# The first norm's factor moved behind the routing, tokens centred in a product, the last FFN unit in halves, and a new order

**Trace summary.** The page is one execution under the profiler, slowest core; times in us unless marked ns, Lnnn a source line. Parts: engine busy times, 40 slices in busy tenths (PEclk is TensorE's granted clock), DMA queues, the critical chain, the costliest instruction groups (busy, mean ns, idle before and its releaser), DMA issues.

```text
span 218.5 us, 3627 instructions
## 1 busy us (share of the span) xinstructions
PE 203.1 (93%) x1075; PEld 163.4 (75%) x1075; DVE 168.5 (77%) x543; ACT 169.0 (77%) x404; POOL 96.2 (44%) x142
## 2 busy tenths in 40 slices
PE   7799999999998997969999799989999999999992
PEld 6479989898877765866878587758777888888870
DVE  2675957969898997799997689746899587777783
ACT  2788887778674585898877789898976989999960
POOL 3658789899931895021036956971412000000000
PEclk9999999999999999999999999999999999999998
DMA  4696024443000000000014201100000514100001
GB/s 130 193 185 206 26 83 144 114 124 101 7 0 0 1 3 0 1 0 0 3 36 159 98 4 48 48 0 0 3 0 0 156 54 133 50 27 21 0 0 51
DMA packets 15353, 12.07 MB, mean 55 GB/s; under 512 B 1694, under 2 KB 12246, under 8 KB 15334
## 3 DMA queue, kind: packets, MB, share of 16 engines
q1 hardware_dynamic: 15334, 11.84, 18.7%
HBM read 11.28 MB, written 0.56 MB: 54 GB/s over the span
## 4 chain that ended last, share of the span: by engine, by line
PE 61%; DVE 17%; POOL 7%; ACT 6%; issue 3%; SPq 2%; DMA 2%; DVEq 0%; POOLq 0%
PE PS L1415 17%; PE PS L1134 7%; PE PS L1135 6%; PE PS L1136 6%; PE PS L1129 4%; PE PS L1260 4%; POOL q L493 4%; PE PS L1235 3%; DMA c_tok<-in_ctx 2%; PE PS L1252 2%; PE PS L1253 2%; DVE E L833 2%; PE PS L1270 1%; PE PS L1220 1%; PE PS L1364 1%
## 5 line engine op out<-in xcount | busy, mean ns | idle before, releaser
L1016 DVE TENSOR_TENSOR hl<-c_tok,hh 128x512 fp32r<-128x512 f32 x64 | 45.3, 710 | 15.4 <-ACT c_tok L700 14.2
L697 ACT ACTIVATE hh<-PS,vec 128x512 fp32r<-128x512 f32 x64 | 44.2, 691 | 11.8 <-PE PS L1136 7.4
L700 ACT ACTIVATE c_tok<-PS,vec 128x512 f32<-128x512 f32 x64 | 43.9, 686 | 0.5 <-DVE hl L1016 0.5
L1415 PE MATMUL PS<-hh,w2h 128*128 128x512 f32 x64 | 27.0, 421 | 1.0 <-DVE hl L1016 1.0
L473 POOL TENSOR_TENSOR rs<-ve,neg_half 128x2 f32<-128x2 f32 x12 | 9.9, 824 | 38.4 <-DVE ve L900 38.4
L1134 PE MATMUL PS<-xh,w1h 128*128 128x512 f32 x64 | 26.2, 410 | 0.4 <-ACT c_tok L700 0.4
L1135 PE MATMUL PS<-xl,w1h 128*128 128x512 f32 x64 | 25.3, 395 | 0.0
L1415 PE MATMUL PS<-hh,w2l 128*128 128x512 f32 x64 | 25.3, 395 | 0.0
L1136 PE MATMUL PS<-xh,w1l 128*128 128x512 f32 x64 | 25.3, 395 | 0.0
L1415 PE MATMUL PS<-hl,w2h 128*128 128x512 f32 x64 | 25.1, 392 | 0.0
L1415 PEld LDWEIGHTS PS<-hh,w2h 128*128 128x128 f32 x64 | 12.0, 188 | 5.8 <-DVE hl L1016 3.3
(11 more groups left out here) (238 smaller groups left out, 534.1 us busy)
## 6 DMA issues: line engine op xcount, KB each, us to landing
wbc<-gates_dram SPq DMA_DIRECT2D x16, 256.0 KB, 3.3
w1r<-in_L_ffn_W SPq DMA_DIRECT2D x8, 256.0 KB, 2.6
w2r<-in_L_ffn_W SPq DMA_DIRECT2D x8, 256.0 KB, 2.9
x_tok<-in_x SPq DMA_DIRECT2D x2, 256.0 KB, 3.7
c_tok<-in_ctx SPq DMA_DIRECT2D x2, 256.0 KB, 4.1
late<-in_L_xattn_Wo SPq DMA_DIRECT2D x1, 512.0 KB, 6.0
wbc<-in_L_ffn_We SPq DMA_DIRECT2D x1, 512.0 KB, 6.3
out_x<-pn_tok SPq DMA_DIRECT2D x1, 256.0 KB, 2.7
```

The source lines that it names most:

```text
L697: act.activation(hh[n % NH][:, :], up_bank(n), ACT.Gelu, bias=b)
L700: act.activation(hx[n % 2], up_bank(n), ACT.Gelu, bias=b).then_inc(gelu_ready, 1)
L1016: dve.tensor_tensor(hl[n % NH][:, :], hx[n % 2], hh[n % NH][:, :].bitcast(f32), ALU.subtract).then_inc(hl_ready, 1)
L1415: last = pe.matmul(down_bank(k), w[:, e, c, :], x[n % NH][:, :], start=start, stop=stop)
```

**Timings so far.**

| | before |
|---|---|
| time, median of 3 | 220.87 us (219.92 to 220.92) |
| profiled execution | 220.31 us, span 218.5 us |
| TensorE busy | 203.1 us, 93% of the span |
| VectorE busy | 168.5 us, 77% |
| ScalarE busy | 169.0 us, 77% |
| GpSimd busy | 96.2 us, 44% |
| chain that ended last | TensorE 61%, VectorE 17%, GpSimd 7%, ScalarE 6% |
| GpSimd mask comparisons (L493) in that chain | 4% |

**Reference program.**

```python
x = x + tanh(g_xattn[0]) * slot_attention(layernorm(x), ctx)
xn = layernorm(x)                                 # "first norm": (x - m) / sqrt(v + 1e-5)
logits = einsum('btd,ed->bte', xn, gate_w)
top_val, top_idx = top_k(logits, 2)
top_w = softmax(top_val)
y_all = einsum('btd,edm->btem', xn, We)
x = x + tanh(g_ffn[0]) * sum(take_along_axis(y_all, top_idx[..., None], 2) * top_w[..., None], 2)
x = x + tanh(g_xattn[1]) * attention(layernorm(x), ctx, ctx)
x = x + tanh(g_ffn[1]) * moe_ffn(layernorm(x))    # gelu(xn @ W1[e] + b1) @ W2[e] + b2, top 2 of 8
```

**Patch.**

1. The product that turns the slots back into tokens has a centring matrix (identity minus 1/128) in place of the identity, and one more column for the mean. GpSimd takes the mean off the input tokens ahead of it, so the sum is centred; the mean is kept in `m1` and added back with the experts.
2. The first norm's factor is not applied to the tokens. The centred tokens themselves are transposed and multiplied, and the factor goes into the tanh of the routing and into the gates. The variance's power is taken of 4(v + eps), so the factor comes with its half.
3. The route masks are one comparison on VectorE for a sequence, where GpSimd had a copy and four small comparisons; GpSimd weighs them with two operations behind it.
4. The last of the 64 units goes through Gelu, subtraction, down product and gating in two halves of 256 columns. The last expert's sums lie in two banks, so the down products of its other three units are halved too.
5. All five lists are in a new order: among others the weights of the experts are split at other places, sequences 2 and 3 come in another turn, and the steps of the first half's norms move.

```diff
+        center = sb("center", [P, P + 1])
...
+            pool.wait_ge(id_ready, 1)
+            pool.tensor_scalar(center[:, 0:P], ident[:, :], 1.0 / D, None, ALU.subtract).then_inc(center_ready, 1)
+            pool.memset(center[:, P:P + 1], 1.0 / D).then_inc(center_ready, 1)
...
+            def center_tokens(s):
+
+                pool.wait_ge(dve_done[s], DVE_AT["first_norm"])
+                for t in range(MT * s, MT * s + MT):
+                    last = pool.tensor_scalar(x_tok[:, t, :], x_tok[:, t, :], mv[:, 0, t, 0:1], None, ALU.subtract)
+                last.then_inc(pool_done[s], 1)
...
+            def route_scale(s):
+
+                pool.wait_ge(tg_ready, 1)
+                pool.wait_ge(pool_done[s], POOL_AT["rstd", 1])
+                pool.tensor_scalar(hr[:, tiles(s)], rs[:, 1, tiles(s)], tg[:, 2:3], None, ALU.mult).then_inc(pool_done[s], 1)
...
-            def route_masks(s):
-                pool.wait_ge(dve_done[s], DVE_AT["ix"])
-                pool.wait_ge(half_tg_ready, 2)
-                pool.tensor_copy(ixf[:, tiles(s), :], ix[:, tiles(s), :]).then_inc(pool_done[s], 1)
-                pool.wait_ge(pool_done[s], POOL_AT["ixf"])
-                for q, n in ((q1, 0), (q2, 1)):
-                    for t in range(MT * s, MT * s + MT):
-                        last = pool.tensor_scalar(q[:, t, :], iota8[:, :], ixf[:, t, n:n + 1], half_tg[:, 2:3], ALU.is_equal, ALU.mult)
-                    last.then_inc(pool_done[s], 1)
-                pool.wait_ge(pool_done[s], POOL_AT["q2"])
-                pool.tensor_tensor(gw1[:, tiles(s), :], q2[:, tiles(s), :], q1[:, tiles(s), :], ALU.subtract).then_inc(pool_done[s], 1)
+            def route_weights(s):
+
+                pool.wait_ge(act_done[s], ACT_AT["tanh"])
+                pool.wait_ge(pool_done[s], POOL_AT["scale"])
+                pool.tensor_tensor(gt[:, tiles(s)], hr[:, tiles(s)], td[:, tiles(s)], ALU.mult).then_inc(pool_done[s], 1)
+                pool.wait_ge(pool_done[s], POOL_AT["gt"])
+                pool.tensor_tensor(w12[:, tiles(s), 0], hr[:, tiles(s)], gt[:, tiles(s)], ALU.subtract).then_inc(pool_done[s], 1)
+                pool.tensor_tensor(w12[:, tiles(s), 1], hr[:, tiles(s)], gt[:, tiles(s)], ALU.add).then_inc(pool_done[s], 1)
+
+            def route_gates(s):
+                w = w12[:, tiles(s), :].rearrange("p t (n a) -> p t n a", a=1).to_broadcast([P, MT, 2, NE])
+                pool.wait_ge(dve_done[s], DVE_AT["masks"])
+                pool.wait_ge(pool_done[s], POOL_AT["wb"])
+                pool.tensor_tensor(q12[:, tiles(s), :, :], q12[:, tiles(s), :, :], w, ALU.mult).then_inc(pool_done[s], 1)
+                pool.wait_ge(pool_done[s], POOL_AT["weighed"])
                 pool.tensor_tensor(gw0[:, tiles(s), :], q1[:, tiles(s), :], q2[:, tiles(s), :], ALU.add).then_inc(pool_done[s], 1)
-
-            def route_gates(s):
-
-                pool.wait_ge(act_done[s], ACT_AT["tanh"])
-                pool.wait_ge(pool_done[s], POOL_AT["qd"])
-                pool.tensor_tensor(gw1[:, tiles(s), :], gw1[:, tiles(s), :], over(td[:, tiles(s)], NE), ALU.mult).then_inc(pool_done[s], 1)
-                pool.wait_ge(pool_done[s], POOL_AT["qt"])
-                pool.tensor_tensor(gw0[:, tiles(s), :], gw0[:, tiles(s), :], gw1[:, tiles(s), :], ALU.add).then_inc(pool_done[s], 1)
...
             def route_tanh(s):
+                act.wait_ge(pool_done[s], POOL_AT["rstd", 1])
                 act.wait_ge(dve_done[s], DVE_AT["dl"])
-                act.activation(td[:, tiles(s)], dl[:, tiles(s)], ACT.Tanh, scale=0.5).then_inc(act_done[s], 1)
+                for t in range(MT * s, MT * s + MT):
+                    last = act.activation(td[:, t:t + 1], dl[:, t:t + 1], ACT.Tanh, scale=rs[:, 1, t:t + 1])
+                last.then_inc(act_done[s], 1)
...
+            def gelu_half(c):
+
+                n = 2 * UNITS - 1
+                b = vec[:, R_B1 + NC * NE - 1:R_B1 + NC * NE]
+                act.wait_ge(w1_ps, n + 1)
+                act.wait_ge(h_used, n - NH + 1)
+                act.wait_ge(hl_ready, n - 1)
+                act.activation(hh[n % NH][:, half(c)], up_bank(n)[:, half(c)], ACT.Gelu, bias=b)
+                act.activation(hx[n % 2][:, half(c)], up_bank(n)[:, half(c)], ACT.Gelu, bias=b).then_inc(last_gelu, 1)
...
             def add_slots(s):
                 dve.wait_ge(half_tg_ready, 2)
                 dve.wait_ge(pe_done[s], PE_AT["slot_tokens"])
-                dve.scalar_tensor_tensor(x_tok[:, tiles(s), :], tiled(GB(s)[:, 0:S]), half_tg[:, 0:1], x_tok[:, tiles(s), :],
+                dve.wait_ge(pool_done[s], POOL_AT["centered"])
+                sums = GB(s)[:, 0:MT * (D + 1)].rearrange("p (t c) -> p t c", c=D + 1)
+                dve.scalar_tensor_tensor(x_tok[:, tiles(s), :], sums[:, :, 0:D], half_tg[:, 0:1], x_tok[:, tiles(s), :],
+                                         ALU.mult, ALU.add).then_inc(dve_done[s], 1)
+                dve.scalar_tensor_tensor(m1[:, tiles(s)], sums[:, :, D], half_tg[:, 0:1], mv[:, 0, tiles(s), 0],
                                          ALU.mult, ALU.add).then_inc(dve_done[s], 1)
 
             def norm_stats(s, k):
...
-                dve.tensor_scalar_add(ve[:, k, tiles(s)], mv[:, k, tiles(s), 1], LN_EPS).then_inc(dve_done[s], 1)
+                a = 4.0 if k == 1 else 1.0
+                dve.tensor_scalar(ve[:, k, tiles(s)], mv[:, k, tiles(s), 1], a, a * LN_EPS, ALU.mult, ALU.add).then_inc(dve_done[s], 1)
...
+            def route_masks(s):
+
+                best = ix[:, tiles(s), 0:2].rearrange("p t (n a) -> p t n a", a=1).to_broadcast([P, MT, 2, NE])
+                each = iota8[:, :].rearrange("p (t n e) -> p t n e", t=1, n=1).to_broadcast([P, MT, 2, NE])
+                dve.wait_ge(consts, 4)
+                dve.wait_ge(dve_done[s], DVE_AT["ix"])
+                dve.tensor_tensor(q12[:, tiles(s), :, :], best, each, ALU.is_equal).then_inc(dve_done[s], 1)
...
-                dve.tensor_scalar(odd_acc[:, t, :], y[1], w[1], None, ALU.mult).then_inc(dve_done[s], 1)
+                dve.tensor_scalar(odd_acc[:, t, :], y[1], w[1], m1[:, t:t + 1], ALU.mult, ALU.add).then_inc(dve_done[s], 1)
...
+            def gelu_low_half(c):
+                n = 2 * UNITS - 1
+                dve.wait_ge(last_gelu, c + 1)
+                dve.tensor_tensor(hl[n % NH][:, half(c)], hx[n % 2][:, half(c)], hh[n % NH][:, half(c)].bitcast(f32),
+                                  ALU.subtract).then_inc(last_low, 1)
...
-                w = slice(c * S, (c + 1) * S)
-                dve.wait_ge(h_used, NC * (k + 1))
+                w = half(c)
+                dve.wait_ge(last_down, c + 1)
                 dve.wait_ge(ld_gates[k % NG], 16 * (k // NG + 1))
                 if c == 0:
                     dve.wait_ge(lT_ps[0], 1)
-                dve.scalar_tensor_tensor(yg[1][:, w], down_bank(k)[:, w], vec[:, R_B2 + NE - 1:R_B2 + NE], wbc[:, k % NG, w],
+                dve.scalar_tensor_tensor(yg[1][:, w], last_down_bank(c), vec[:, R_B2 + NE - 1:R_B2 + NE], wbc[:, k % NG, w],
                                          ALU.add, ALU.mult).then_inc(last_gated, 1)
 
...
             def slot_tokens(s):
                 pe.wait_ge(dve_done[s], DVE_AT["slots", ITERS])
-                transposes(GB(s), lambda j: slots[:, (MT * s + j) * P:(MT * s + j + 1) * P], MT).then_inc(pe_done[s], 1)
+                pe.wait_ge(center_ready, 2)
+                for j in range(MT):
+                    last = pe.matmul(GB(s)[:, j * (D + 1):(j + 1) * (D + 1)], slots[:, (MT * s + j) * P:(MT * s + j + 1) * P],
+                                     center[:, :], start=True, stop=True)
+                last.then_inc(pe_done[s], 1)
...
             def norm_columns(s, k):
-                pe.wait_ge(act_done[s], ACT_AT["norm", k])
-                pe.wait_ge(dve_done[s], DVE_AT["norm", k])
+
                 if k == 1:
                     pe.wait_ge(act_done[s], ACT_AT["attn_keys"])
-                transposes(SC(s), lambda j: xn_tok[:, MT * s + j, :], MT).then_inc(pe_done[s], 1)
+                    pe.wait_ge(dve_done[s], DVE_AT["x1"])
+                else:
+                    pe.wait_ge(act_done[s], ACT_AT["norm", k])
+                    pe.wait_ge(dve_done[s], DVE_AT["norm", k])
+                src = x_tok if k == 1 else xn_tok
+                transposes(SC(s), lambda j: src[:, MT * s + j, :], MT).then_inc(pe_done[s], 1)
 
             def parts(s, j):
...
-                for w, x, start, stop in ((w2h, hh, c == 0, False), (w2h, hl, False, False), (w2l, hh, False, c == NC - 1)):
-                    last = pe.matmul(down_bank(k), w[:, e, c, :], x[n % NH][:, :], start=start, stop=stop)
+                parts = ((w2h, hh, c == 0, False), (w2h, hl, False, False), (w2l, hh, False, c == NC - 1))
+                if k == 2 * NE - 1:
+                    for q in range(2):
+                        for w, x, start, stop in parts:
```

(162 more changed lines are left out.)

177 lines of the change are left out of this document (50 added, 127 removed).

**Effect.** Faster: a run takes 3.0% less time than it did.

The changed kernel takes 213.74 us, the median of four runs (212.9 to 214.7), against 220.89 us; the ratio is 0.970, 95% interval 0.964 to 0.976. A few executions of a kernel fall in a slower state (226.61 us in one of the four of the kernel before), and every ratio here leaves these out.

A forecast was written before the change was run, and what follows sets the result against it. TensorE bounds most of the kernel, so only its idle time can be won: 2.3 us for the routing, 0.4 us for the halves, 0.3 us for the order. 220.9 - 3.0 = 217.9 us, between 215.3 and 220.6.

The forecast's parts named there:

- the worth of the order: All lists: the new order may win 0.3 us of the idle time between 120 and 170 us.
- the worth of the routing: Routing, 60 to 100 us: a shorter chain wins half of TensorE's 4.8 us idle in three stretches, counted as 2.3 us.
- What bounds the kernel: Whole kernel: TensorE, busy 203.1 of 218.5 us, loses no product of weight, so only its idle time can be won.
- the lengths that it named: Routing chain: normalised tile 0.39 us, comparisons 1.57 and 1.55 us out; three steps near 0.22 us each in.
- the other idle time: TensorE's idle time outside the routing stretches, about 2.7 us between 120 and 170 us; 0.3 us may be won.
- 0.4 us for the halves: Kernel's end: first gating overlaps the second product, worth 0.44 us; four shorter Gelu passes cost somewhat more; 0.4 us counted.
- The other side: Slot iterations: new order starves TensorE, GpSimd's centring delays the slots' factors; 222.3 us, slower given 0.13.

**Why the prediction was right in direction and wrong in size.**

The main cause of the 7.15 us is the pair of new operations and new order. The new operations take GpSimd's power and the masks off the path to TensorE, and with that short path an order that has other work in its place can be used. In the old order, with a harmless place for the centring, the new operations gave 217.0 us, 3.9 us less than before; the new order on top gave 213.7 us. The new order with the old operations took 235.2 us. With only the masks put back on GpSimd the changed kernel took 218.4 us; with only the factor put back on the tokens, and one weight split moved behind the power, it took 226.8 us. The gain lies mostly ahead of the last FFN. Between the kernel before and the changed kernel with the last unit whole, whose traces both start at full pace, the first up product of the last FFN comes 5.2 us earlier (100.0 and 94.8 us); the units take 0.9 us less from there to the last one's first up product, and the end 0.9 us less, of which 0.8 us is the shorter last store.

The step of the forecast that failed is the worth of the order, counted as 0.3 us and measured as about 3 us; the worth of the routing was too small as well, 2.3 us against about 3.5 us. Direction and bound were read rightly. The sizes were not, and the two were priced apart though the order only pays with the new operations.

- **What bounds the kernel: TensorE, whose idle time alone can be won.** Right about TensorE, too narrow about the idle time. Between the two profiled spans, 5.6 us apart, idle time fell from 15.4 to 10.8 us, by 4.6 us, and busy time by 1.0 us, though the changed kernel's products were slow at the start. Against the trace with the last unit whole, which starts as fast as the kernel before, the span falls by 7.0 us, of which 3.9 us are idle time (15.4 to 11.5 us) and 3.1 us busy time. A likely reason, not traced further: a product's row is longer than its own share of the engine (0.28 us for 256 columns, while the next one starts 0.12 us later), so short pauses between products count as busy, and the forecast didn't count them.
- **Half of 4.8 us of idle time for the routing between 60 and 100 us, 2.3 us (half of 4.8 is 2.4).** Too small. The chain did get shorter, 2.8 us of GpSimd steps behind the top two became a comparison on VectorE and two steps of 0.24 and 0.22 us, but its worth was capped by the idle time of three stretches of the old order, and halved; the lengths that it named also add up to 1.3 us for one sequence and 2.2 us for two, not 1.7 and 3. The operations alone gave 3.9 us with the tail included, so about 3.5 us here, known to 2 us either way. In the new order the masks by themselves are worth 4.7 us. About 3.0 us of that lie before the last FFN, where 2.8 us of idle time in ten also left slow products behind them, 0.43 us in place of 0.23 us. About 2.0 us lie behind its start, where sequences 2 and 3 are routed, and which the forecast had put with the other idle time. The price of removing a link was taken from the waits of the kernel before, and those were small because its order had been fitted around the link; that it was fitted so is an argument, not a measurement.
- **0.3 us for the new order.** This is the larger miss: about 3 us. It was priced as a change of its own, filling the idle time between 120 and 170 us. It is not of its own: GpSimd's power stands behind the weight splits, at 64.66 us, which only pays when no token waits for it. The same order cost 14 us without that. Nor can its gain be read from one wait: it took TensorE's wait for the norm of the last FFN, at 98 us, from 1.7 to 0.3 us (still 1.7 us with the new operations in the old order), but waits of 0.6 and 0.7 us came in its place.
- **0.4 us for the halves.** The trace has it, 8.2 against 7.8 us from the last unit's start to the end, but the times do not: 213.4 us without halves, 213.7 us with. Nor did it come by the overlap that was forecast: the first gating waits for another step of VectorE and starts at 208.57 us, behind the start of the last product (208.44 us). It decides nothing here.
- **The other side: the order starves TensorE in the slot iterations and GpSimd's centring delays the slots' factors, 222.3 us.** It did not happen in the changed kernel: from 10 to 60 us TensorE is idle for 0.04 us, where it was 0.7 us. The danger was real, though: with all four centring steps of sequences 2 and 3 at 42 us in the old order, TensorE waited 2.1 us for such a factor and the kernel took 218.8 us, 1.7 us more than with them placed late.

**What to carry to other kernels.**

When a change removes a dependency and reorders the lists, price the pair, not each: a link that looks half hidden may be hidden at the cost of a worse order, and then the removal pays a second time when the order is made anew. Look at what stands ahead of the removed step in the new lists (here the weight splits ahead of the power): if the step may now be late, the order is where the rest of the gain lies. A stall of TensorE of 2 us or more can cost more than its length, since the products behind it may run at half pace; look at the granted clock behind it, for one such stall here left it at 1.00. And ask of a wait at a shared line which step it belongs to: most of the 2.7 us of waiting for normalised tokens stood at norms whose operations the change leaves alone.

**What the runs showed of the hardware.**

TensorE's granted clock fell in the middle of a kernel, not only at its start. In the stretch in which it stood for 2.8 us in ten (masks on GpSimd) the mean was 0.85; with the order alone it was 0.65 and 0.55 in two stretches, and 256-column products came in 0.43 us in place of 0.22 us each. In the changed kernel, idle for 0.9 us in that stretch, it stayed at 1.00. The length of one stall does not decide it alone. Three stalls of nearly the same length, with the clock behind them:

| stall of TensorE | granted clock, by stretches of 2 us |
|---|---|
| 2.08 us, to 44.99 us (new operations in the old order) | 1.00 in each from 44 to 50 us |
| 2.17 us, to 76.70 us (masks on GpSimd) | 0.74, 0.50, 0.91 from 76 to 82 us |
| 1.97 us, to 62.87 us (factor on the tokens) | 1.00, 0.56, 0.50, 0.50, 0.74 from 62 to 72 us |

Ahead of the second there are three shorter waits from 70 us on. Ahead of the first and the third TensorE had worked without a pause of 0.15 us for over 10 us, and what tells these two apart the runs don't show. At the start of the changed kernel's profiled execution the same two products took 1.92 us, against 1.02 us with the last unit whole, while the clock column showed 1.00 for both; the later work was shifted by 1.84 us, nearly the distance between the two groups of its times (212.9 and 214.6 us). That the groups come from it is likely, but only one execution of the changed kernel was traced.
